# A fused token, attention and expert block on one core: the opening of the first batch and the split of the output weights are rearranged

### Which function is being tuned?

```python
# x (4,5,128,128), txt (4,512,256), all f32; D 256, 16 heads of 64, 8 experts
tokens = patchify(x, 8)                          # (4, 256, 320)
h = einsum('bnf,fd->bnd', tokens, tok_W)
h = (h - mean(h)) * rsqrt(var(h) + 1e-5) * gamma
h = concatenate([h, txt], axis=1)                # (4, 768, 256)
xa = rmsnorm(layernorm(h), norm_w)
q, k, v = heads(xa @ Wq), heads(xa @ Wk), heads(xa @ Wv)
attn = softmax(causal(q @ k.T * 0.125))
a = sigmoid(xa @ Wg) * (attn @ v)
h = h + merge(a) @ Wout
z = layernorm(h)
p = softmax(z @ gate_w)                          # per token over 8 experts
top_p, idx = top_k(p.T, 192)                     # each expert takes 192 tokens of a batch
y = gelu(z[idx] @ w1[e]) @ w2[e] * top_p
h = h + scatter_add(y, idx)
```

### What was edited?

The first batch's image is loaded once, unshifted, and its tokens are formed by eight taps on 40 partitions with weights in `first_w`, laid over `p_hi`. SyncE loads only the columns of two pairs of the query and key weights at first; GpSimd issues the value weights and the rest behind the image and the constants. VectorE takes the statistics of the text tiles ahead of the image tiles, one variance step each in place of two, and the text sides of the projections come first. Value pieces 3, 4, 5, 0, 1, 2 are all computed in the opening (before: 0 and 1), two of them behind the maxima. The value weights are split by ScalarE (high) and GpSimd (low) in place of VectorE. The output weights are loaded in pair 0 and split in eight slices in pair 1 by ScalarE and GpSimd, where VectorE had split them at the end of pair 0. The three-tap token weights are loaded after pair 0's spreads.

```diff
-    VALUES_FIRST = (0, 1)
+    VALUES_FIRST = (3, 4, 5, 0, 1, 2)
...
+        first_w = over("first_w", [P, PATCH, D], F32, "p_hi")
...
-            return [(b, i) for i in VALUES_AT.get((p, slot), ()) if b < B]
+            return [(b, i) for i in VALUES_AT.get((p, slot), ()) if b < B and (b > 0 or i not in VALUES_FIRST)]
...
-            for i in range(4):
+            for i in (1, 3):
                 fill(("x", 0, i), True)
-            proj(0)
+            for i in (1, 3):
+                fill(("proj", 0, i), True)
+            for i in (0, 2):
+                fill(("x", 0, i), True)
+            for i in (0, 2):
+                fill(("proj", 0, i), True)
             for i in VALUES_FIRST:
                 fill(("v", 0, i), True)
...
-                for g in range(SHIFTS - 1):
-                    for c in range(C_IN):
-                        load_image(sp, 0, g, c, img_in_0)
-                load_text(sp, 0, txt_in)
+                for c in range(C_IN):
+                    load_image(sp, 0, 0, c, img_in_0)
+                for i, src in enumerate((Wq, Wkv)):
+                    sp.dma_start((wq_raw, wk_raw)[i][:, :, 0:2 * P],
+                                 src.rearrange("(c p) n -> p c n", p=P)[:, :, 0:2 * P]).then_inc(qk_w_in_0, 16)
...
-                    sp.wait_ge(pj_free, PJ["proj", n, 2 * which + 1] + 1)
+                    sp.wait_ge(pj_free, max(PJ["proj", n, 2 * which], PJ["proj", n, 2 * which + 1]) + 1)
...
+                    if n == 0:
+                        for g in range(SHIFTS):
+                            taps = len(range(g, PATCH, SHIFTS))
+                            src = tok_W.rearrange("(r q) d -> r q d", q=PATCH)[:, g:PATCH:SHIFTS, :]
+                            sp.dma_start(tok_w[ROWS * g:ROWS * g + ROWS, 0:taps, :], src).then_inc(tok_w_in, 16)
...
-                            sp.wait_ge(o_w_cut, 2)
+                            sp.wait_ge(o_w_cut, PAIRS)
...
@@ -627,13 +644,8 @@
             def _(pool):
 
                 stage_v = stage[:].rearrange("p (c n) -> p c n", c=DC)
+                wq_src = Wq.rearrange("(c p) n -> p c n", p=P)
                 wv_src = Wkv.rearrange("(c p) n -> p c n", p=P)
-                pool.dma_start(stage_v[:, :, HEADS:VCOLS], wv_src[:, :, INNER:2 * INNER]).then_inc(v_w_in, 16)
-                pool.dma_start(stage_v[:, :, 0:HEADS], Wg.rearrange("(c p) n -> p c n", p=P)).then_inc(v_w_in, 16)
-                for c in range(C_IN):
-                    load_image(pool, 0, SHIFTS - 1, c, img_in_last)
-                pool.dma_start(wq_raw[:], Wq.rearrange("(c p) n -> p c n", p=P)).then_inc(qk_w_in, 16)
-                pool.dma_start(wk_raw[:], Wkv.rearrange("(c p) n -> p c n", p=P)[:, :, 0:INNER]).then_inc(qk_w_in, 16)
...
+                pool.wait_ge(img_in_0, 16 * C_IN)
+                pool.wait_ge(const_in, CONSTS_IN)
+                pool.dma_start(stage_v[:, :, HEADS:VCOLS], wv_src[:, :, INNER:2 * INNER]).then_inc(v_w_in, 16)
+                pool.dma_start(stage_v[:, :, 0:HEADS], Wg.rearrange("(c p) n -> p c n", p=P)).then_inc(v_w_in, 16)
+                pool.dma_start(wq_raw[:, :, 2 * P:INNER], wq_src[:, :, 2 * P:INNER]).then_inc(qk_w_in, 16)
+                pool.dma_start(wk_raw[:, :, 2 * P:INNER], wv_src[:, :, 2 * P:INNER]).then_inc(qk_w_in, 16)
+                pool.wait_ge(qk_w_in_0, 32)
+                split_pair(0)
+
+                pool.wait_ge(x_ready, 1)
+                pool.wait_ge(v_w_cut, 1)
+                pool.tensor_tensor(wv[1][:], stage_v, wv[0][:], ALU.subtract).then_inc(v_w_cut, 1)
+                split_pair(1)
                 pool.wait_ge(qk_w_in, 32)
-                split_pair(0)
-                split_pair(1)
-
-                pool.wait_ge(v_w_cut, 2)
-                pool.dma_start(stage[:, 0:PAIRS * D].rearrange("p (k n) -> p k n", k=PAIRS),
-                               Wout.rearrange("(k p) n -> p k n", p=P)).then_inc(o_w_in, 16)
+                stage_o = stage[:, 0:PAIRS * D].rearrange("p (k n) -> p k n", k=PAIRS)
                 for n in range(NP):
                     if n + 2 < NP:
                         split_pair(n + 2)
                     for hd in range(2):
                         for i in range(NPIECE):
                             low_part(n, hd, i)
+                            if n == 1 and NPIECE * hd + i < PAIRS:
+                                k = NPIECE * hd + i
+                                pool.wait_ge(o_w_hi, k + 1)
+                                pool.tensor_tensor(wo[1][:, k, :], stage_o[:, k, :], wo[0][:, k, :],
+                                                   ALU.subtract).then_inc(o_w_cut, 1)
+                        if n == 0 and hd == 0:
+                            pool.wait_ge(v_w_cut, 2)
+                            pool.dma_start(stage_o, Wout.rearrange("(k p) n -> p k n", p=P)).then_inc(o_w_in, 16)
                         if n == NP - 2:
                             cut_low(pool, 1, 0, hd, w_lo_pool)
                             if hd:
...
+                    if i == (1 if n == 0 else 0):
                         pe.wait_ge(pair_w, 4 * n + 4)
                     for c in range(DC):
...
                     bank = pj_empty(("tok", b, t))
-                    if b:
-                        pe.wait_ge(img_in, 16 * IMG_DMAS * b)
+                    if b == 0:
+
+                        gr = GRID // NTI
+                        for k in range(PATCH):
+                            lhs = img[0:ROWS, gr * t:gr * t + gr, k:IMG:PATCH]
+                            mm = pe.matmul(bank[:, 0:D], lhs, first_w[0:ROWS, k, :],
+                                           start=k == 0, stop=k == PATCH - 1)
+                        mm.then_inc(pj_full, 1)
+                        return
+                    pe.wait_ge(img_in, 16 * IMG_DMAS * b)
+                    pe.wait_ge(tok_w_in, 16 * SHIFTS)
                     for k in range(TAPS):
                         rows = ROWS * min(SHIFTS, PATCH - SHIFTS * k)
                         gr = GRID // NTI
...
-                    if i == 0:
+                    if b == 0 and half == 1:
+                        pe.wait_ge(x_first, 1)
+                    elif i == 0:
...
                     bank = pj_empty(("v", b, i))
-                    if i == 0:
+                    if b == 0 and i == VALUES_FIRST[0]:
+                        pe.wait_ge(v_w_cut, 2)
+                    elif b > 0 and i == 0:
 
                         pe.wait_ge(pj_free, PJ["x", b, 3] + 1)
-                        if b == 0:
-                            pe.wait_ge(v_w_cut, 2)
                     t, h0, nh, ng = V_PIECES[i]
...
-                pe.wait_ge(img_in_last, 16 * C_IN)
-                pe.wait_ge(img_in_0, 16 * C_IN * (SHIFTS - 1))
+                pe.wait_ge(img_in_0, 16 * C_IN)
                 for t in range(NTI):
                     project_tokens(0, t)
-                for i in range(4):
+                for i in (1, 3):
                     turn_x(0, i)
                 pe.wait_ge(pj_free, PJ["x", 0, 3] + 1)
-                for i in range(4):
+                for i in (1, 3):
                     project(0, i)
-                for i in VALUES_FIRST:
+                for i in (0, 2):
+                    turn_x(0, i)
+                pe.wait_ge(pj_free, PJ["x", 0, 2] + 1)
+                for i in (0, 2):
+                    project(0, i)
+                for i in VALUES_FIRST[:4]:
                     value_piece(0, i)
                 pe.wait_ge(spread_q, SPREAD)
                 pe.wait_ge(spread_k, SPREAD)
                 for i in range(NPIECE):
                     max_piece(0, 0, i)
+                for i in VALUES_FIRST[4:]:
+                    value_piece(0, i)
+                turn_maxima(0, 0)
                 for i in range(4):
                     project(1, i)
-                turn_maxima(0, 0)
...
+                    if n == 1 and NPIECE * hd + i < PAIRS:
+                        k = NPIECE * hd + i
+                        act.wait_ge(o_w_in, 16)
+                        act.activation(wo[0][:, k, :], stage[:, D * k:D * k + D], ACT.Copy).then_inc(o_w_hi, 1)
...
+                act.dma_start(first_w[0:ROWS], tok_W.rearrange("(r q) d -> r q d", q=PATCH)).then_inc(const_in, 16)
+                load_text(act, 0, txt_in)
                 act.dma_start(gamma[:], tok_gamma.rearrange("(a d) -> a d", a=1).broadcast_to([P, D])).then_inc(const_in, 16)
-                for g in range(SHIFTS):
-                    taps = len(range(g, PATCH, SHIFTS))
-                    src = tok_W.rearrange("(r q) d -> r q d", q=PATCH)[:, g:PATCH:SHIFTS, :]
-                    act.dma_start(tok_w[ROWS * g:ROWS * g + ROWS, 0:taps, :], src).then_inc(const_in, 16)
                 for c in range(DC):
...
-                for i in range(4):
+                for i in (1, 3):
                     x_hi(0, i)
-                for i in range(4):
+                for i in (1, 3):
+                    project_hi(0, i)
+                act.wait_ge(v_w_in, 32)
```

(118 more changed lines are left out.)

### Where does the old version spend its time?

One profiled execution on the slowest core, in us unless ns is written; L12 is line 12 of the kernel. 1 busy time (PEld: TensorE's weight loads), 2 busy tenths in 40 slices (PEclk: granted clock), 3 DMA queues, 4 the chain that ended last, 5 costly groups with the idle time before them and its releaser, 6 DMA issues.

```text
span 1185.1 us, 27118 instructions
## 1 busy us (share of the span) xinstructions
PE 1045.8 (88%) x10244; PEld 895.3 (76%) x10244; DVE 826.4 (70%) x2367; ACT 705.0 (59%) x1616; POOL 654.5 (55%) x668
## 2 busy tenths in 40 slices
PE   1478998999999899999899989998877999799996
PEld 0346786788788678878678777776777899699996
DVE  2546668866967967786878898888563888266561
ACT  0236665666656567656566655567655766387762
POOL 4027655667555566655456654567654776644433
PEclk9788999999999999999999999999988999899998
DMA  7122321123331222343111222223244564755652
GB/s 173 56 68 56 83 69 42 41 58 82 84 87 47 54 65 52 73 99 86 41 45 41 72 52 68 69 78 88 91 151 126 125 166 79 195 131 138 187 134 27
DMA packets 85416, 103.07 MB, mean 87 GB/s; under 512 B 19782, under 2 KB 78550, under 8 KB 85286
## 3 DMA queue, kind: packets, MB, share of 16 engines
q1 hardware_dynamic: 66960, 78.72, 24.4%
q0 software_dynamic: 10576, 17.13, 8.0%
q10 hardware_dynamic: 7750, 5.49, 2.2%
HBM read 50.67 MB, written 12.73 MB: 53 GB/s over the span
## 4 chain that ended last, share of the span: by engine, by line
PE 62%; DVE 20%; ACT 6%; issue 4%; DMA 4%; POOL 2%; SPq 1%; DVEq 0%; POOLq 0%; ACTq 0%
PE pj_b L752 28%; PE mx_b L780 4%; PE mx_b L752 4%; PE st_b L798 4%; PE st_b L800 4%; DVE mx_b L1515 3%; PE st_b L752 3%; PE o_b L824 3%; PE o_b L828 3%; PE o_b L826 3%; DMA img<-in_x 2%; DVE mx L1518 2%; PE tr_b L839 1%; PE pj_b L867 1%; PE st_b L803 1%
## 5 line engine op out<-in xcount | busy, mean ns | idle before, releaser
L670 POOL TENSOR_TENSOR p_lo<-p,p_hi 128x512 f16<-128x512 f32 (+1 forms) x384 | 396.3, 1044 | 313.8 <-ACT p_hi L1228 311.4
L1227 ACT ACTIVATE p<-st_b 128x512 f32<-128x512 f32 (+1 forms) x384 | 207.6, 541 | 141.8 <-PE o_b L828 72.1
L1228 ACT ACTIVATE p_hi<-st_b 128x512 f16<-128x512 f32 (+1 forms) x384 | 208.4, 543 | 0.0
L1515 DVE CUSTOM_DVE_ANT_0 mx_b<-mx_b,mask_q 128x128 f32<-128x128 f32 (+3 forms) x384 | 163.9, 466 | 19.7 <-PE mx_b L780 19.3
L800 PE MATMUL st_b<-query_max,key_max 65*128 65x512 f16 (+3 forms) x512 | 155.7, 310 | 0.0
L798 PE MATMUL st_b<-query_both,key_both 128*128 128x512 f16 (+3 forms) x512 | 149.1, 310 | 5.1 <-DMA query_max<-m_row 3.5
L824 PE MATMUL o_b<-v_hi,p_hi 128*128 128x65 f16 x1344 | 141.4, 196 | 8.4 <-DVE heads_out L1540 4.8
L780 PE MATMUL mx_b<-key_both,query_both 128*128 128x512 f16 (+3 forms) x512 | 127.2, 315 | 22.3 <-DVE mx L1515 12.7
L824 PEld LDWEIGHTS o_b<-v_hi,p_hi 128*128 128x128 f16 x1344 | 124.3, 99 | 28.8 <-DVE heads_out L1540 12.3
L826 PE MATMUL o_b<-v_lo,p_hi 128*128 128x64 f16 x1344 | 140.6, 194 | 0.0
L828 PE MATMUL o_b<-v_hi,p_lo 128*128 128x65 f16 x1344 | 140.5, 195 | 0.0
(11 more groups left out here) (187 smaller groups left out, 2963.2 us busy)
## 6 DMA issues: line engine op xcount, KB each, us to landing
w_raw<-in_L_ffn_w SPq DMA_DIRECT2D x60, 512.0 KB, 4.9
query_both<-cut_q_hi SPq DMA_DIRECT2D x128, 96.0 KB, 2.2
query_max<-cut_q_lo SPq DMA_DIRECT2D x64, 96.0 KB, 2.2
key_both<-cut_k_hi SPq DMA_DIRECT2D x64, 96.0 KB, 2.2
key_both<-cut_k_lo SPq DMA_DIRECT2D x64, 96.0 KB, 2.2
key_max<-cut_k_hi SPq DMA_DIRECT2D x64, 96.0 KB, 2.2
ffn_rows<-xn SPq DMA_DIRECT2D x4, 768.0 KB, 4.5
w_raw<-in_L_ffn_w ACTq DMA_DIRECT2D x4, 512.0 KB, 4.3
```

Of the source, the lines that this page charges most:

```text
L670: pool.tensor_tensor(p_lo[:, hd, at:at + w], p32[:, e % RING32, 0:w], p_hi[:, hd, at:at + w], ALU.subtract).then_inc(p_lo_done, 1)
L1227: act.activation(p32[:, e % RING32, 0:w], st_b[:, i % 2, 0:w], ACT.Exp, scale=SCALE)
L1228: act.activation(p_hi[:, hd, at:at + w], st_b[:, i % 2, 0:w], ACT.Exp, scale=SCALE).then_inc(st_free, 1)
L1515: r = dve.tensor_tensor_reduce(scores, scores, mask_q[:, 512 - w:512], 1.0, MASKED, ALU.add, ALU.max, mx[:, hd, col:col + 1])
```

### What were the times without the change?

| | |
|---|---|
| median of 3 runs | 1190.98 us (1190.09 to 1194.29) |
| the profiled execution's own time | 1186.89 us |
| its span | 1185.1 us |
| TensorE matmul (PE) busy | 1045.8 us, 88% |
| VectorE (DVE) | 826.4 us, 70% |
| ScalarE (ACT) | 705.0 us, 59% |
| GpSimd (POOL) | 654.5 us, 55% |

### Faster or slower?

Change in run time: -0.87%.

| | before | after |
|---|---|---|
| median of 5 runs | 1190.26 us (1189.35 to 1194.29) | 1182.77 us (1175.54 to 1184.56) |
| profiled execution | 1186.89 us, span 1185.1 us | 1175.54 us, span 1173.6 us |
| TensorE matmul busy | 1045.8 us, 88% | 1054.7 us, 90% |

The ratio of the times is 0.9913 (95% interval 0.9884 to 0.9942): the kernel became faster, by 7.5 us in the medians. The profiled pair differs by 11.35 us; the five executions after lie up to 9 us apart, and the profiled one is the fastest of them.

The account below looks back on a forecast made before the run. The prediction took the opening's serial chain of loads, VectorE statistics and small projections as the bound; minus 11, plus 5, minus 5, minus 2 and minus 3 sum to minus 16 us, giving 1175 us, range 1167 to 1184.

Parts of the forecast that it names:

- The loads: Opening: with about 1.8 MB ahead of it, TensorE's first matmul starts near 15 us instead of 26.40 us, minus 11 us.
- The taps: Opening's token matmuls: sixteen instead of six, 14.6 us at the old pace, some 10 us with a rising clock, plus 5.
- The statistics: Opening, last token to last key cut: text work done earlier or alongside cuts 24.8 us to 19 to 20, minus 5.
- The value pieces: Opening: four more value pieces partly fill TensorE's waits for spread keys and maxima and leave pair zero, minus 2 us.
- The output weights: End of pair zero: VectorE's split, moved to eight ScalarE and GpSimd slices beside pair one, mostly hides, minus 3 us.

### Why was the prediction right in direction and its sum too large?

**The outcome.** The kernel went from 1190.26 to 1182.77 us, ratio 0.9913 (0.9884 to 0.9942); forecast were 1175 us and a range of 1167 to 1184 us. The cause is that the first batch's opening ends earlier: ScalarE copies one row of maxima for each head, ahead of that head's scores, and the copy of the first row went from 73.31 to 61.72 us in the profiled pair, 11.59 us, and the last of the 64 still had 11.78 us. What shows the cause are runs that took parts of the opening back: with the 2.6 MB of later weights issued first again the first row came 5.62 us later and the time rose to 0.9976 (0.9950 to 1.0002) of the old kernel's, clear of the changed kernel's interval; with the text statistics held back until the tokens it came 4.49 us later, at 0.9952 (0.9930 to 0.9975), where the intervals overlap.

**The loads: forecast minus 11 us, measured minus 13.2.** The estimate took the 1.8 MB left ahead of the first matmul at the old rate, 10.5 us, and allowed 4.5 us more for the start of the queues and small packets; 2.7 us were enough. The first token matmul went from 26.40 to 13.17 us. Holding back the later weights makes 6.49 us of this, as the run that issued them first shows. The other 6.74 us came with the smaller first set and its new order, which no run took apart. What was still waited for at the end were 8 KB of gate weights, which the tokens do not use.

**The taps: forecast plus 5 us, measured plus 8.5. This is the step that failed most.** The one image load saves bytes, but the tokens now take 32 matmul records on 40 partitions in place of 12 on 120. The forecast multiplied right, sixteen matmuls at the old pace being 14.6 us, and then let the clock rise on the way to come to 10. It did not rise: in the changed kernel all 32 records took 627 ns or more and the group 14.01 us against 5.48. With three of the eight taps the group took 5.48 us and the first row of maxima came 8.13 us earlier, so the loss lay nearly whole on the path. With TensorE raised to 2.4 GHz beforehand by 24 dense matmuls the group took 11.35 us: the clock fell to 1.2 GHz in the middle of it.

**The statistics: forecast minus 5 us, measured minus 5.1.** VectorE now takes the text tiles' statistics while the image is loaded and its tokens are formed. From the last token matmul to the last key cut it was 24.8 us before and is 19.6 us now (27.18 to 46.81). Holding the text statistics back costs 4.49 us of it.

**The value pieces: forecast minus 2 us, measured near nothing.** Six value pieces were to be computed in the opening in place of two, the four more of them filling waits there and leaving pair 0. From the last key cut to the first row of maxima 16.66 us became 14.91, which is 1.75 us. But from pair 0's second row to pair 1's first it took 1.98 us longer (the lead went from 11.85 to 9.87). The traces point for both to another move in the same edit, which the forecast does not name: TensorE now transposes the maxima of the first head before it projects pair 1, and did so after it in the old kernel. From the last key cut to the first maxima it took longer, 7.43 us in place of 6.84, and only from there to the row less, 7.48 us in place of 9.82. And pair 1's last key spread is issued 10.17 us behind the first row of maxima where it was 8.09 us, about the 1.98 us later. Before:

```profile
81.40 0.60 SPq L511 DMA_DIRECT2D key_max<-cut_k_hi  x1
```

In the old kernel value pieces filled TensorE's time until that spread had landed. The changed kernel's TensorE stands idle behind its own, issued at 71.89 us, until it can have landed (2.2 us):

```profile
71.89 0.60 SPq L523 DMA_DIRECT2D key_max<-cut_k_hi  x1
```

```profile
74.35 0.54 PE L808 MATMUL mx_b<-key_both,query_both 128*128 128x128 f16 x3 [1.96 <-issue]
```

The profile names no releaser for this gap, so the spread is inferred from its time. No run tested this step, neither the pieces nor the order.

**The output weights: forecast minus 3 us, measured minus 1.2.** The raw weights' split into a high and a low part moved from VectorE to eight slices on ScalarE and GpSimd. VectorE's block of 3.8 us is gone, and pair 1's second row leads by 14.66 us; one head later it leads by 10.73. The slices took 5.9 us of GpSimd, which was busy 10.00 of 10.00 us from 95 to 105 us, where its low parts of the probabilities wait behind them; with the split on VectorE it was busy 6.25 us of the same ten. With the split on VectorE and the load left in pair 0, pair 2 was 1.15 us later and the median 1181.12 us, no slower. The slices hid less than was thought. What the move is needed for is the load. The old kernel issued it at 29.45 us, ahead of the spreads; in the run with load and split put back it was issued in the new opening as soon as the value weights were split and met the spreads, whose landings rose from 2.2 to 5.3 us, and this cost 2.86 us before the first row.

**The sum.** In the profiled pair: minus 13.2, plus 8.5, minus 5.1 and minus 1.75 make 11.6 us, and about 1 us goes in pairs 0 and 1, against a forecast of 16. The loads' 2.2 us more than forecast hid a part of what the taps (3.5 us), the value pieces (2) and the output weights (1.8) fell short; without them the median, 1.2 us below the range's upper end, would by this sum have left it, and that is luck. The median shows 7.5 us. The rest is not settled by a run: executions of the changed kernel differ by 9 us, in step with the mean clock in the main (1175.54 us at 0.975, 1184.56 us at 0.970), and in the traces of the variants stretches at 1.2 GHz fall on other heads.

### What carries over to other kernels?

In an opening that waits for loads, count what stands ahead of the first matmul in all queues, hold the rest back, and do meanwhile what the first small load allows. Price added matmuls at the pace the rows show, the slow one in an opening, and take no rise of the clock for granted; fewer bytes bought with more matmuls gave 13.2 us and took 8.5 back. A big load or a block of work that is moved is not gone: ask what runs beside it in its new place.

### What did the runs show of the hardware?

- TensorE's clock did not follow its busy share. In the warmed run it was at 2.4 GHz after 7.42 us of 24 matmuls of 128x512 on 128 partitions, and fell to 1.2 GHz at about 16.4 us, while the f32 token matmuls on 40 partitions kept the engine busy 4.00 of 4.00 us; it was 0.50 from 17 to 24 us at a busy share of 1. The f32 type alone does not do it: in the changed kernel f32 projections and value pieces on 128 partitions ran without a gap from 41.48 us at a granted clock of 0.50, and at about 47.3 us it went to 1.00. What in the token matmuls does it was not taken apart. The Trainium skill, "TensorE: Matmul & The Clock Gate", section "Part 1: The HAM clock gate", has the array at 2.4 GHz once it has been busy and at 1.2 when idle; for these matmuls the trace does not agree, and the measurement decides.
- The granted clock can read 1.00 at the start of a trace where the pace is the slow one. In the changed kernel it is 1.00 from 13 to 34 us, though the token matmuls take 627 ns (398 ns at the high clock) and the projections from 33.39 us on follow each other every 0.32 us, against 0.17 us from 61.24 us on, where it reads 1.00 as well. In an opening the clock is read from the durations.
- A matmul of the same columns takes as long on 40 partitions as on 120: 12 records took 5.48 us in both.
- The DMAs that spread 96 KB landed in 2.2 us alone, and most of them in 4.8 to 5.5 us beside a load of 1 MB that was issued 2.0 us before the first of the key spreads.
